# VectorE's work on the first stage's pieces moved one to two slots later in a fused four-layer graph network

### What does this kernel compute?

```python
x = _layernorm(x + prelu(adj @ (x @ W0) + bias0))                 # L0
x = _layernorm(x + adj @ (x @ W1) + bias1)                        # L1
# L2: five gated steps with A = (adj != 0)
for l in range(5):
    m = h @ weight[l]; agg = A^T @ m; h = gru_cell(agg, h)        # r, z sigmoid, n tanh
x = _layernorm(x + h * mask)
# L3: five node groups of the first 25 nodes, two normalised graph convolutions each
x = _layernorm(x + fused)
```

### What does the change do?

In each step's five pieces VectorE's work is put elsewhere: the normalisation of L1's sum from part 4 to part 0 of the next step, that of L0's sum from part 0 to part 1, the apply of L0's normalisation from part 2 to parts 3 and 4 (two graphs each), and the PReLU addition from part 3 to part 4. The work of layer L3's adjacency on VectorE goes from slots of part 1 to slots of part 2. In the head, the wait for all small parameters goes from step 0 to step 1, the two layer weights get a semaphore each, the parts of the second bias, the gate biases and the first adjacencies' comparison move by a step or more, and the loads of steps 4 to 7 go ahead of three adjacency loads. GpSimd's code, and ScalarE's order within the pieces, are as they were.

```diff
+            for k in range(4, ALONE):
+                load_a(k)
+            for s in range(2):
+                load_b(s, 0)
             sp.dma_start(adj25[:, :].rearrange("s (i j) -> s i j", i=NODES),
                          adj[:, 0:NODES, 0:NODES]).then_inc(w_ld_a25, 16)
...
-            for s in range(2):
-                load_b(s, 0)
-            for k in range(4, ALONE + 2):
+            for k in range(ALONE, ALONE + 2):
                 load_a(k)
...
             def weights(k):
                 if k == 0:
                     weights_top()
-                    bias_parts(1)
+                    fusion_top()
                 if k == 1:
                     weights_all()
-                    fusion_top()
+                    bias_parts(1)
                 if k == 2:
                     weights_scaled()
+                    gate_biases()
...
                 if k == 6:
                     message_weights((4,))
-                    gate_biases()
                     first_x()
+                if k == 7:
+                    first_adjacency()
             run_a(dve, step_a, weights)

             def piece_a(part, k, m, has):
-                if part == 0 and has(2) and k > ALONE:
+                if part == 0 and has(4) and k > ALONE:
+                    p = m % 2
+                    norm(WS1[p], ST1, MV1[p], G4, a_w1, k - 3, a_bs1, a_mv1)
+                if part == 1 and has(2) and k > ALONE:
                     p = m % 2
                     norm(WS0[p], ST0, MV0[p], G4, a_w0, k - 1, a_bs0, a_mv0)
-                if part == 2 and has(2):
-                    p = m % 2
-                    apply(lambda i: cols(X1[(m - 2) % 4], i), WS0[p], MV0[p], RS0[p], G4, a_rs0, k - 1, a_x1)
                 if part == 3 and has(3):
                     p = (m - 3) % 2
                     dve.wait_ge(a_z1, k - 2)
                     dve.wait_ge(a_x2, k - 4)
                     nc.vector.tensor_tensor(WS1[p][:, :], a_bank(2, k)[:, :], X1[(m - 3) % 4][:, :], ALU.add)\
                       .then_inc(a_w1, 1)
-                if part == 3 and has(1):
+                if part >= 3 and has(2):
+                    p = m % 2
+                    dve.wait_ge(a_rs0, k - 1)
+                    for i in (0, 1) if part == 3 else (2, 3):
+                        last = nc.vector.tensor_scalar(cols(X1[(m - 2) % 4], i), cols(WS0[p], i),
+                                                       MV0[p][:, 2 * i:2 * i + 1], RS0[p][:, i:i + 1],
+                                                       ALU.subtract, ALU.mult)
+                    if part == 4:
+                        last.then_inc(a_x1, 1)
+                if part == 4 and has(1):
                     dve.wait_ge(a_un, k)
                     dve.wait_ge(a_xu, k)
                     nc.vector.scalar_tensor_tensor(WS0[(m - 1) % 2][:, :], UN[:, :], nalpha[:, 0:1],
                                                    WS0[(m - 1) % 2][:, :], ALU.mult, ALU.add).then_inc(a_w0, 1)
-                if part == 4 and has(3):
-                    p = (m - 3) % 2
-                    norm(WS1[p], ST1, MV1[p], G4, a_w1, k - 2, a_bs1, a_mv1)
...
-                if t % PIECES == 1 and t >= L3_FROM:
+                if t % PIECES == 2 and t >= L3_FROM:
                     normalised(t // PIECES - L3_FROM // PIECES)
...
             def weights(k):
                 if k == 0:
+                    pe.wait_ge(w_bias, 6)
+                    pe.wait_ge(w_ld_w0, 16)
+                if k == 1:
                     pe.wait_ge(w_ld_tr, 16 * 5)
                     nc.tensor.transpose(bank[5][:, 0:P], mask_sb[:, :], ident[:, :])
                     nc.tensor.transpose(bank[5][:, 2 * P:2 * P + SMALL], small[:, :], ident[0:SMALL, 0:SMALL])\
                         .then_inc(w_tr, 1)
-                    pe.wait_ge(w_bias, 6)
-                    pe.wait_ge(w_ld_misc, 16 * 2)
-                if k == 1:
                     pe.wait_ge(w_sc, W_TOP)
                     nc.tensor.transpose(bank[6][0:1, 0:P], w_top[:, :], ident[:, :]).then_inc(w_topp, 1)
                 if k == 2:
                     pe.wait_ge(w_bias, 13)
+                    pe.wait_ge(w_ld_w1, 16)
...
-L3_FROM, L3_DEG, L3_AN, L3_POWS = 21, 6, 12, 14
+L3_FROM, L3_DEG, L3_AN, L3_POWS = 22, 6, 12, 14
```

More of the change, by code:

```diff
@@ L225, in graph_stack_kernel @@
         w_ld_fw = sem("w_ld_fw")
-        w_ld_misc = sem("w_ld_misc")
+        w_ld_w0, w_ld_w1 = sem("w_ld_w0"), sem("w_ld_w1")
         w_ld_bias = sem("w_ld_bias")
@@ L423, in _ @@
             sp.dma_start(alpha[:, :], prelu_a.partition_broadcast(P)).then_inc(w_ld_bias, 16)
-            sp.dma_start(w0_sb[:, :], w0).then_inc(w_ld_misc, 16)
+            sp.dma_start(w0_sb[:, :], w0).then_inc(w_ld_w0, 16)
             sp.dma_start(sc_raw[:, 0:3 * P].rearrange("p (g d) -> p g d", g=3),
@@ L437, in _ @@
             load_a(2)
-            sp.dma_start(w1_sb[:, :], w1).then_inc(w_ld_misc, 16)
+            sp.dma_start(w1_sb[:, :], w1).then_inc(w_ld_w1, 16)
             sp.dma_start(fw[:, :], fusion_w.partition_broadcast(P)).then_inc(w_ld_fw, 16)
             load_a(3)
-            sp.dma_start(adj25[:, :].rearrange("s (i j) -> s i j", i=NODES),
-                         adj[:, 0:NODES, 0:NODES]).then_inc(w_ld_a25, 16)
             def load_b(s, it):
@@ L447, in load_b @@
                 sp.dma_start(v4(ADJR[s % 2][:, :]), adj_nm[:, bass.ds(q * G4, G4), :]).then_inc(b_lda[s % 2], 16)
+            for k in range(4, ALONE):
+                load_a(k)
             for s in range(2):
                 load_b(s, 0)
-            for k in range(4, ALONE + 2):
+            sp.dma_start(adj25[:, :].rearrange("s (i j) -> s i j", i=NODES),
+                         adj[:, 0:NODES, 0:NODES]).then_inc(w_ld_a25, 16)
+            for k in range(ALONE, ALONE + 2):
                 load_a(k)
@@ L796, in weights @@
             def weights(k):
-                if k == 0:
+                if k == 1:
                     act.wait_ge(w_tr, 1)
@@ L800, in weights @@
                     nc.scalar.activation(smallT[:, :], bank[5][:, 2 * P:2 * P + SMALL], ACT.Copy).then_inc(w_ev, 1)
-                if k == 2:
                     act.wait_ge(w_v, W_FMX)
@@ L1185, in first_x, with first_adjacency @@
                       .then_inc(b_sxl, 1)
+            def first_adjacency():
                 for s in range(2):
```

### What does the profiler show before the change?

How to read it: one execution, slowest core, us unless ns; L and a number is a source line. 1 busy time by engine, 2 the same in 40 slices (tenths; PEclk the granted TensorE clock), 3 DMA queues, 4 the chain that set the end, 5 groups by cost and what they waited for, 6 DMA issues and landing times.

```text
span 1164.0 us, 19370 instructions
## 1 busy us (share of the span) xinstructions
PE 1013.0 (87%) x6010; PEld 599.4 (51%) x6010; DVE 864.1 (74%) x2190; ACT 777.3 (67%) x1319; POOL 748.0 (64%) x853
## 2 busy tenths in 40 slices
PE   5888888888997889889888788888888999999895
PEld 4754445554554445445445454445444544457784
DVE  4977777778777777677877787778776887794655
ACT  3767676665866566666766567676666888785553
POOL 2645556666776676867775677666766888786311
PEclk9989999999999889999999899998899999999998
DMA  6233236332442235432443235532363356532121
GB/s 173 82 73 83 57 70 108 65 73 55 100 100 58 55 55 109 100 75 56 87 97 82 55 55 105 112 64 55 67 120 62 57 90 124 86 74 61 29 58 28
DMA packets 295338, 90.72 MB, mean 78 GB/s; under 512 B 222447, under 2 KB 295108, under 8 KB 295236
## 3 DMA queue, kind: packets, MB, share of 16 engines
q1 hardware_dynamic: 295236, 89.49, 38.3%
HBM read 28.67 MB, written 8.81 MB: 32 GB/s over the span
## 4 chain that ended last, share of the span: by engine, by line
PE 30%; POOL 29%; issue 20%; ACT 9%; DVE 9%; SPq 2%; DMA 1%; POOLq 0%; DVEq 0%; ACTq 0%
POOL shared L722 7%; PE psum L1498 6%; PE psum L1503 6%; PE psum L1499 6%; POOL shared L676 4%; PE psum L1422 4%; POOL x3q L609 4%; POOL yb L708 2%; POOL shared L700 2%; PE psum L1578 2%; ACT shared L937 2%; POOL m L646 2%; PE psum L1530 2%; POOL yb L692 1%; DVE shared L1275 1%
## 5 line engine op out<-in xcount | busy, mean ns | idle before, releaser
L1498 PE MATMUL psum<-shared,wh_hi 128*128 128x512 f16 x480 | 185.8, 387 | 107.0 <-DVE shared L1275 87.8
L676 POOL TENSOR_TENSOR shared<-shared 128x512 f16<-128x512 f32 x128 | 150.8, 1178 | 160.9 <-ACT shared L890 160.4
L722 POOL TENSOR_TENSOR shared<-shared 128x512 f32<-128x512 f32 x160 | 203.4, 1271 | 72.9 <-ACT shared L937 72.3
L879 ACT ACTIVATE psum<-shared,nbn,nunscale 128x512 f32<-128x512 f32 x160 | 124.7, 779 | 151.4 <-DVE shared L1289 151.3
L1503 PE MATMUL psum<-shared,wx_hi 128*128 128x512 f16 x480 | 189.3, 394 | 4.7 <-DVE shared L1301 3.6
L1498 PE MATMUL psum<-shared,wx_hi 128*128 128x512 f16 x480 | 190.8, 397 | 0.0
L1499 PE MATMUL psum<-shared,wx_lo 128*128 128x512 f16 x480 | 190.0, 396 | 0.0
L1503 PE MATMUL psum<-shared,wh_hi 128*128 128x512 f16 x480 | 185.4, 386 | 0.0
L1499 PE MATMUL psum<-shared,wh_lo 128*128 128x512 f16 x480 | 184.9, 385 | 0.0
L1275 DVE SCALAR_TENSOR_TENSOR shared<-psum,bhn,shared 128x512 f32<-128x512 f32 x160 | 118.6, 741 | 42.7 <-ACT shared L908 41.5
L908 ACT ACTIVATE shared<-psum,brz,unscale 128x512 f32<-128x512 f32 x160 | 124.2, 776 | 37.2 <-PE psum L1503 33.6
(11 more groups left out here) (186 smaller groups left out, 1825.0 us busy)
## 6 DMA issues: line engine op xcount, KB each, us to landing
m<-in_adj_dram SPq DMA_DIRECT2D x32, 256.0 KB, 3.3
m<-in_x_dram SPq DMA_DIRECT2D x32, 256.0 KB, 3.6
adjr<-in_adj_dram SPq DMA_DIRECT2D x32, 256.0 KB, 3.2
out_dram<-x SPq DMA_DIRECT2D x8, 768.0 KB
shared<-shared SPq DMA_TRANSPOSE x192, 3.1
out_dram<-shared SPq DMA_DIRECT2D x32, 50.0 KB
v<-in_L_gnn_W_dram SPq DMA_DIRECT2D x10, 128.0 KB, 2.4
x3q<-x SPq DMA_DIRECT2D x16, 50.0 KB
```

The lines of the kernel that those rows point to most:

```text
L676: nc.gpsimd.tensor_tensor(HT_LO[s % 2], HT[s][:, :], HT_HI[s % 2], ALU.subtract).then_inc(b_htl, 1)
L722: nc.gpsimd.tensor_tensor(ZH[s % 2][:, :], ZW[s % 2][:, :], HT[s][:, :], ALU.mult).then_inc(b_zh, 1)
L879: nc.scalar.activation(C_B, RT[s % 2][:, :], ACT.Tanh, bias=nbn[:, 0:1], scale=nunscale[:, 0:1])\
L1498: mm(dst, w_h[:, col:col + P], h[:, :], start=start, stop=False)
```

### What were the times without the change?

| what | value |
|---|---|
| median of 3 runs | 1166.43 us (1163.73 to 1168.01) |
| profiled execution: time, span | 1165.9 us, 1164.0 us |
| TensorE busy | 1013.0 us (87%) |
| VectorE busy | 864.1 us (74%) |
| ScalarE busy | 777.3 us (67%) |
| GpSimd busy | 748.0 us (64%) |
| mean granted TensorE clock | 0.951 of full speed |

### What happened to the run time?

The edit saved 10.8% of the run time.

The changed kernel takes 1039.62 us (median; 1038.7 to 1041.25) against 1166.55 us beside it: a ratio of 0.8916, 95% interval 0.8896 to 0.8936. That is 127 us less, far outside the predicted range on the fast side.

A forecast was written before the change was run, and what follows sets the result against it. It took TensorE, held up by VectorE's waits for GpSimd, as pacing the kernel: 1166 - 50 (idle time) + 6 (GpSimd and ScalarE as next limits) - 2 (head) = 1120 us, range 1092 to 1148.

The forecast's parts named there:

- The cause that was named: Mid-run, VectorE waits 77.3 us at the apply and 47.3 us at the PReLU addition for GpSimd, delaying TensorE 83.7 us.
- The sum: Mid-run, TensorE idle time of 3.5 us a period less 1.4 gives 2.1, estimated over 24 periods as 50 us gained.
- the 6 us below: Mid-run, about 6 us of the gain given back to GpSimd and ScalarE, which become the next limits.
- The give-back that was feared: Fifth slot: half the apply and the PReLU addition, 2.7 us, replace the normalisation, adding some 1.4 us before the bank's release.
- the slowing by GpSimd that was feared for the fifth slot: Slower case, 0.04: the fifth slot's 2.7 us grow under GpSimd's work, its product also late; 1 us lost a period, about 1190.
- that wait hidden: GpSimd's wait for the two normalisations in their own slot costs nothing, since its next product waits for the late sigmoid anyway.
- The head: Start of the kernel: its loosened waits should give another 2 us.

### Why the time fell by twice and more what was forecast

**The cause that was named is the main one.** VectorE works in order and stood in two slots of five for GpSimd, 81.4 us at the apply of L0's normalisation and 49.9 us at the PReLU addition, from the first to the last addition of layer L1; TensorE stood 87.8 us behind VectorE for the bank of the candidate gate. After the change both VectorE waits are gone and TensorE's is 10.3 us. With the new order of VectorE's pieces as the only change the kernel took 1047.3 us, so that 119 of the 127 us are its doing. With the apply alone put back it took 1117.5 us, with the PReLU addition alone put back 1108.7 us.

**The step that failed: taking TensorE as what paces these slots, and its idle time as all that could be gained.** The sum took idle time, 3.5 us a period at most, out of a period whose busy time it held as given. TensorE did not set the period: with 67.6 us of extra products in the kernel before, the slots with pieces took only 5.4 us longer. And its busy time was not given: the granted clock was 0.95 there before and 1.00 after, a mean of its two levels, 1.2 and 2.4 GHz, and the same products took 738.6 us before and 693.9 after. Those 44.6 us, 1.7 a period, were missing from the sum; the idle time removed was 75.9 us, 2.9 a period, where the sum counted 2.1. Together they are the 120.5 us of these slots. Of the 81 us by which the forecast fell short, then, 44.6 are busy time and some 26 idle time that the sum left in; the 6 us below are most of the rest. A drop of the clock can be seen in the kernel before, in TensorE's rows from 263 to 269 us:

```profile
263.86 0.39 PE L1498 MATMUL psum<-shared,wh_hi 128*128 128x512 f16 x1 [2.31 <-DVE shared L1275]
...
265.69 0.64 PE L1503 MATMUL psum<-shared,wx_hi 128*128 128x512 f16 x1
...
267.40 0.63 PE L1498 MATMUL psum<-shared,wx_hi 128*128 128x512 f16 x1
...
268.59 0.38 PE L1498 MATMUL psum<-shared,wh_hi 128*128 128x512 f16 x1
```

VectorE had stood 3.57 us for GpSimd at the PReLU addition, and TensorE behind it 2.31 us. A product of 512 columns then takes 0.63 us where it takes 0.38 at the full clock, and this goes on for some 3.5 us. There are 23 such spells of slow products in the slots with pieces, each at or within 3 us behind an idle stretch of 2.0 to 4.1 us, and 22 of these idle stretches were waits for VectorE's release of the bank. After the change TensorE's longest wait there is 1.75 us, and no product of 512 columns is slow. That idleness was the cause was tried: the kernel before with extra products put into the idle stretches had a clock of 0.99 there. The Trainium skill says in "TensorE: Matmul & The Clock Gate", section "What's actually happening", that the throttled state is the default and activity releases it; the two runs agree, with 0.95 at 87% busy and 1.00 at 96%.

**The clock's share was worth something only because the waits went too.** The run with the idle time filled had the clock back and still took 1175.6 us against 1166.4: while VectorE stands for GpSimd, a loop through VectorE, ScalarE and GpSimd sets the period (32.7 us there, 32.5 before), and a faster TensorE alone does not shorten it. One turn of the loop in the kernel before: VectorE's L1289, late behind the apply, starts at 128.35 us; ScalarE's L879 has waited 2.25 us for it, its L890 follows, and GpSimd's L676 has waited 3.38 us for that; behind L676 comes L646, for which VectorE's L1228 has waited 1.74 us when it starts at 132.97. The chain of work that ended last, followed back through the whole span, shows the same; the first line is before, the second after:

```profile
PE 30%; POOL 29%; issue 20%; ACT 9%; DVE 9%; SPq 2%; DMA 1%; POOLq 0%; DVEq 0%; ACTq 0%
PE 47%; DVE 24%; issue 11%; ACT 11%; POOL 3%; SPq 1%; DMA 1%; DVEq 0%; POOLq 0%; ACTq 0%
```

GpSimd falls from 29% of the span to 3%; in the run with the idle time filled it has 28%. Once the waits are gone TensorE sets the pace, busy for 693.9 of 725.2 us, and each product at full clock counts. The filler itself may have delayed the product behind it, so how many of the 44.6 us would come from the clock alone stays open.

**The give-back that was feared came to 0.4 us a period.** The forecast charged 1.4 us, because half the apply and the PReLU addition would take 2.7 us ahead of the bank's release in the fifth slot, where a normalisation of some 1.3 us had stood. In one such slot that was read, from 122.92 to 124.92 us, they take 2.0 us, and the release comes 0.4 us before TensorE needs it. What is left of TensorE's wait for VectorE, 10.3 us, lies in 11 of the 25 fifth slots. Half the apply took 1.34 us from start to start in the slot that was read, more than the 1.03 charged; the smaller size comes from the PReLU addition. It took 1.66 us in a slot of the kernel before, from 132.97 to 134.63 us, while GpSimd's multiplication for stage B (L722) ran from 132.81 to 134.08; in its new place it takes 0.74 in the slot that was read, and over the stretch its mean went from 1.18 to 0.96 us. The Trainium skill explains such a doubling in "SBUF — State Buffer", section "Who interferes with whom": a VectorE operation with two SBUF inputs and a GpSimd operation that reads SBUF exclude each other, and the later one blocks. The rows agree: in each of the 12 slots of 25 in which the addition took over 1.6 us before, and the six after, one of GpSimd's operations had started 0.05 to 0.16 us ahead of it, and it ended 0.53 to 0.55 us behind that one. One of the six after:

```profile
291.77 1.15 POOL L709 TENSOR_TENSOR yb<-shared 128x512 f32<-128x512 f16 x1
291.82 1.65 DVE L1241 SCALAR_TENSOR_TENSOR m<-m,x3q 128x512 f32<-128x512 f32 x1
...
294.19 0.39 PE L1509 MATMUL psum<-shared,wh_hi 128*128 128x512 f16 x1 [1.27 <-DVE shared L1285]
```

So the slowing by GpSimd that was feared for the fifth slot does happen, in six of 25, and these six hold 7.8 of the 10.3 us. The room is small: with both normalisations put back where they were and all else as changed, 3.3 us stood ahead of the release, TensorE idled 0.73 us in the slot that was read, and the kernel took 1070.0 us. Moving the normalisations was thus worth 30 us, given the rest of the change; the forecast had counted that room, at its 1.3 us a period or 31 us over 24 periods.

**The 6 us charged to GpSimd and ScalarE as next limits did not come either.** TensorE's wait for ScalarE's sigmoid of Z went from 11.0 to 14.1 us, and GpSimd has no wait for the statistics that VectorE now takes in the same slot number. The forecast called that wait hidden; the timeline shows why there is none: GpSimd reaches the piece of a slot about one slot after VectorE, and statistics that were ready at 107.95 us had their root taken at 112.83. The same distance explains the old waits. A root that GpSimd took in part 1 was due on VectorE in part 2, which VectorE reached at the very time at which GpSimd reached part 1.

**The two waits share their cost.** The PReLU addition's wait does not follow from the apply's: with the apply moved and only the PReLU addition in its old place, its wait was 61.3 us, not less than the 49.9 it had been. Each wait alone costs 69 to 78 us, together more than the 119 us of the whole new order: a single stop a period already lowers the clock to 0.96 and leaves TensorE 76 to 82 us idle.

**The head** was put at 2 us. All of the change that is not in VectorE's pieces came to 7.7 us, the difference between the medians without and with it, 1047.3 and 1039.6 us; in the profiled executions 3.8 us of it lie ahead of the first L1 addition. The rest was not traced to a cause.

### What carries over to other kernels?

Where engines share a software pipeline, count the distance between producer and consumer in time on the trace, not in slot numbers: here VectorE ran a slot ahead of GpSimd, so "one slot later" in the program was no distance at all, and one or two slots more ended VectorE's waits of 131 us and left TensorE 10.3 us of its own. When idle time of TensorE is to go, look at the granted clock of that stretch and add what its products would save at the full clock, but only if TensorE sets the pace afterwards. And fill a slot only up to the time at which the release in it is needed: here some 1.3 us more in one slot of five, where 0.4 us had been to spare, gave back 30 us.

### What did the runs show of the hardware that was not expected?

In a TensorE that was 87% busy over 845.7 us the granted clock fell to its lower level in 23 spells, each at or within 3 us behind an idle stretch of 2.0 to 4.1 us; the mean was 0.95, and with the clock at 1.00 the same products took 44.6 us less. A VectorE operation with two SBUF inputs (the PReLU addition, 128x512 in float32) took 0.74 us, or 1.65 when one of GpSimd's operations had started just ahead of it; over 25 executions the mean was 1.18 us before and 0.96 after.
